# Where twelve dequantization steps and one value projection stand in the opening of a gated cross-attention and FFN kernel

## The diff under test

Two edits, both in tables. In `UNITS` the unit ("v", 7, 3) moves from in front of the three query units to behind them. In `UNIT_STEPS` the twelve bends of the opening are given to other units: v4, v5, v6, vx0, vx1, v7, k3, k4, k5, vx2, vx3, and the last unit, kx3. No bend stands behind a query unit or a block of transposes. The number of bends in the opening stays at twelve, so the attention and FFN positions get the same steps as before. The last of the first chunk's eight bends, and with it POOL's multiplication, moves from k3 to k4. The rounding of the fourth tile of query weights moves with v7.

```
@@ UNITS
-          ("vx", 0, 7), ("vx", 1, 0), ("x", 2, 1), ("x", 3, 2), ("v", 7, 3), ("q", 0, 4), ("q", 1, 5), ("q", 2, 6),
+          ("vx", 0, 7), ("vx", 1, 0), ("x", 2, 1), ("x", 3, 2), ("q", 0, 4), ("q", 1, 5), ("q", 2, 6), ("v", 7, 3),
           ("k", 3, 7)]
@@ UNIT_STEPS
-UNIT_STEPS = {u: 1 for u in range(NU - 13, NU - 1)}
+
+UNIT_STEPS = {u: 1 for u, unit in enumerate(UNITS + LEAD_UNITS) if u >= FIRST and unit[0] in ("v", "vx", "k")}
+UNIT_STEPS[NU - 1] = 1
```

## The computation

```
n = layernorm(x);  hidden = concat(context, n)          # keys and values see both
q = n @ Wq.T   (16 heads of 96);  k, v = hidden @ Wk.T, hidden @ Wv.T   (4 heads of 96)
x = x + tanh(g_xattn) * (softmax(q k^T / sqrt(96)) v) @ Wo.T
Wg, Wu, Wd = NF4_CODE[codes] * absmax                   # blocks of 64 codes share one absmax
n = layernorm(x)
x = x + tanh(g_ffn) * (silu(n @ Wg.T) * (n @ Wu.T)) @ Wd.T     # 1792 hidden units
```

## Where the time went without the edit

| | us |
|---|---|
| median of 3 runs | 440.89 (440.3 to 441.86) |
| profiled execution, its own time | 440.63 |
| span of that execution | 438.8 |
| PE busy | 420.1 (96%) |
| ACT busy | 283.0 (64%) |
| DVE busy | 249.0 (57%) |
| POOL busy | 173.7 (40%) |

### One profiled run, no edit

One profiled execution on the slowest core, in us unless ns is written; L12 is line 12 of the kernel. 1 busy time (PEld: TensorE's weight loads), 2 busy tenths in 40 slices (PEclk: granted clock), 3 DMA queues, 4 the chain that ended last, 5 costly groups with the idle time before them and its releaser, 6 DMA issues.

```text
span 438.8 us, 5352 instructions
## 1 busy us (share of the span) xinstructions
PE 420.1 (96%) x2008; PEld 331.6 (76%) x2008; DVE 249.0 (57%) x397; ACT 283.0 (64%) x275; POOL 173.7 (40%) x118
## 2 busy tenths in 40 slices
PE   5999799999999999999999799999998999999996
PEld 4999679766777777777777577666886898888884
DVE  3988367646464473564557946632479335964314
ACT  5366976297865756837757447699464589988210
POOL 5012123055743944926628608359452020330300
PEclk9999999999999999999999999999999999999999
DMA  8960100685365454468652615646546087400002
GB/s 279 332 203 2 49 0 26 236 246 136 83 200 122 155 164 139 145 138 286 200 127 92 206 27 163 216 102 224 105 148 212 13 320 247 142 3 0 0 1 96
DMA packets 24042, 61.27 MB, mean 140 GB/s; under 512 B 9296, under 2 KB 9552, under 8 KB 24016
## 3 DMA queue, kind: packets, MB, share of 16 engines
q1 hardware_dynamic: 24016, 60.93, 46.2%
HBM read 51.12 MB, written 9.73 MB: 139 GB/s over the span
## 4 chain that ended last, share of the span: by engine, by line
PE 78%; DVE 9%; DMA 7%; ACT 4%; issue 1%; SPq 0%
PE bank L594 16%; PE bank L482 15%; PE bank L484 14%; PE bank L483 14%; PE bank L560 5%; PE bank L580 5%; PE bank L576 5%; PE bank L577 5%; DMA wf_raw<-ffn_weights 2%; ACT code_in L710 2%; DVE wf L800 2%; DMA softmax_sums<-rden 1%; DMA wq_raw<-in_wq_t 1%; DMA den<-oS 1%; DVE negmax L831 1%
## 5 line engine op out<-in xcount | busy, mean ns | idle before, releaser
L710 ACT ACTIVATE code_in<-code_in 128x1536 f32<-128x1536 f32 (+1 forms) x112 | 166.2, 1485 | 1.3
L734 ACT ACTIVATE prob<-bank 128x1024 f32<-128x1024 f32 x48 | 48.9, 1019 | 64.8 <-PE bank L580 64.8
L594 PE MATMUL bank<-prob,v 128*97 128x512 f32 x192 | 89.9, 592 | 0.0
L831 DVE TENSOR_REDUCE negmax<-bank 128x1 fp32r<-128x768 f32 x64 | 61.1, 955 | 39.7 <-PE bank L560 39.3
L948 POOL TENSOR_TENSOR scale_in<-code_in,scale_in 128x1536 f32<-128x1536 f32 x11 | 38.5, 3502 | 80.0 <-ACT code_in L710 79.9
L482 PE MATMUL bank<-xT_hi,wf 128*128 128x256 f32 (+1 forms) x160 | 52.8, 330 | 1.0 <-issue 0.6
L560 PEld LDWEIGHTS bank<-kT,qT_hi 96*128 96x128 f32 x128 | 37.0, 313 | 21.0 <-DVE negmax L831 10.2
L484 PE MATMUL bank<-xT_hi,wf 128*128 128x256 f32 (+1 forms) x160 | 52.2, 326 | 0.0
L483 PE MATMUL bank<-xT_lo,wf 128*128 128x256 f32 (+1 forms) x160 | 52.1, 326 | 0.0
L560 PE MATMUL bank<-kT,qT_hi 96*128 96x512 f32 (+1 forms) x128 | 45.9, 441 | 6.2 <-DVE negmax L831 3.9
L594 PEld LDWEIGHTS bank<-prob,v 128*97 128x97 f32 x192 | 29.8, 163 | 27.9 <-issue 26.6
(11 more groups left out here) (104 smaller groups left out, 860.9 us busy)
## 6 DMA issues: line engine op xcount, KB each, us to landing
code_in<-in_codes SPq DMA_DIRECT2D x14, 768.0 KB, 5.7
scale_in<-in_absmax SPq DMA_DIRECT2D x28, 384.0 KB, 6.7
ffn_weights<-scale_in SPq DMA_DIRECT2D x11, 768.0 KB, 4.4
wf_raw<-ffn_weights SPq DMA_DIRECT2D x11, 768.0 KB, 7.1
wq_raw<-in_wq_t SPq DMA_DIRECT2D x24, 256.0 KB, 5.4
wo_raw<-in_wo_t SPq DMA_DIRECT2D x7, 768.0 KB, 5.4
rB<-softmax_sums SPq DMA_DIRECT2D x16, 192.0 KB, 3.7
ctx_raw<-in_ctx_t SPq DMA_DIRECT2D x8, 256.0 KB, 6.7
```

What stands on the lines that cost most here:

```text
L594: mm = pe.matmul(bank[0:HD + 1, 6, :], v[b][:, t, g, :], prob[:, k % RING, a, :], start=t == 0, stop=t == KT - 1)
L710: act.activation(src.bitcast(F32), src if j == 0 else src.bitcast(F32), ACT.Prelu, bias=bias, scale=scale, alpha=alpha).then_inc(bent, 1)
L734: act.activation(prob[:, k % RING], bank[:, bass.ts(k % 2, 2), :], ACT.Exp, scale=SCALE).then_inc(exp_done, 1)
L831: dve.tensor_reduce(negmax[:, n % 2, t:t + 1], bank[:, 4:6, :].rearrange("p a n -> p (a n)")[:, 0:KEYS], AX.X, ALU.max, negate=True).then_ ...
```

## Forecast, written ahead of the run

PE was taken to bound the kernel; gains of 2.50 (query wait), 1.64 (low clock), 0.58 and 0.28 (maximum waits), limited by the chain of 3.68, left 3.34: 440.63 - 3.34 = 437.3 us, range 435.5 to 439.3.

## On the chip

The edit hardly moved the run time (-0.48%).

The changed kernel takes 439.43 us in the median of 13 runs (436.87 to 440.22), beside 440.89 in 13 runs of the kernel before. The ratio is 0.9952, with a 95% interval from 0.9936 to 0.9968, so about 2.1 us are gained (1.4 to 2.8). The forecast was 3.34 us less than before, 437.3, in a range from 435.5 to 439.3; the median lies 0.13 above that range. The profiled execution took 436.87, with a span of 435.1; it is the fastest of the 13, and how the others differ from it is half of this document.

The account below looks back on a forecast made before the run.

Parts of the forecast that it names:

- The wait behind k3: PE idle 2.35 us before the first leading scores, as bends delay the query copies; removing it starts them 2.50 earlier.
- The chain of 3.68: In the opening, from a long key unit's end through ACT copy, DVE lo part and maximum to leading scores: 3.68 us.
- The sum of 3.34 for the opening: Fourth leading scores at 60.00 instead of 63.34; this gain of 3.34 us should pass to the end.
- 1.64 of it from the low clock: In k4, 3.3 us of clock at half pace would go, counted as 1.64 us gained.
- The clock falling once more behind the new waits: Rival in the opening: the new wait of 1.23 lowers the clock, costing some 1.65 us, time 438.9; chance 0.11.
- The late bend at kx3: At the opening's end, the last bend has no gap and delays the first exponential 1.0 us, at no cost.
- DVE beside POOL: POOL's multiplication overlaps k5's lo part; no hold taken, upper bound 0.94; rival, DVE held: 438.2, chance 0.05.
- The other low stretch: Clock at 0.66 from 250 to 255, costing 1.7 us, taken as untouched; rival that it goes: 435.6, chance 0.06.
- at most one: For k5's lo part: DVE and POOL don't block each other when DVE takes at most one SBUF input; no hold.

## Afterwards

### Why the prediction was right or wrong, point by point

The mechanism held in the opening. The forecast of 437.3 is near the profiled execution (436.87) partly by luck, as that was the fastest of 13; the typical execution was slower, with a low clock late in the kernel that the prediction took as given, and perhaps with less lost in the opening of the kernel before than it counted.

- **The wait behind k3 was ACT's bends between the query copies**: right in kind. The bends alone bring the whole opening; the order alone brings nothing. It was more bends than those between the copies, though: the chain of the kernel before has five in a row on ACT ahead of q2's copy (at 40.24, 42.10, 43.99, 46.00 and 48.19), and the first three stand behind x2, x3 and v7, ahead of the first query copy.
- **The chain of 3.68 sets the pace afterwards**: right. From the end of k3 to the second leading scores it is 53.11 - 49.43 = 3.68, and from the end of k5 (56.23 + 0.40) to the fourth 3.68 again. The waits are 0.58 and 1.21 against 0.57 and 1.23 forecast.
- **The sum of 3.34 for the opening**: right for the execution that it was made against, 14.20 - 10.88 = 3.32. As a gain between typical executions it was too large: where the kernel before keeps its full clock in the opening, it is 13.66 - 10.88 = 2.78.
- **1.64 of it from the low clock**: right as time lost by PE, too large as a price. It cost 0.54, since the maxima would have held PE anyway. The sum escaped this only because it was made along the chain to its end, not from the losses. The runs of the kernel before point the same way: on the chip of the run with the bends alone, four of its 16 executions are at 0.996, one low stretch less than most, and took 441.1 to 442.1, no less than the median of 441.0; which stretch they lack isn't known.
- **The clock falling once more behind the new waits** (one of the rivals): didn't happen. Its time of 438.9 is nearer to the measured median than the forecast is, but all seven profiles of the changed kernel have full clock there, and filling the waits changed nothing.
- **The late bend at kx3**: right, the first exponential is at 66.85 (66.7 forecast), and the second waits for PE by 0.79 (some 0.6).
- **DVE beside POOL**: right where it was priced. The lo part of k5 took 1.40 at 57.87, under POOL's multiplication (3.52 from 55.40).
- **The other low stretch, taken as given**: wrong, and this is the step that failed. The prediction said that nothing in the change touches it, kept its 1.7 us as a fixed term, and left only a chance that it goes. Behind the same wait, three of seven profiles of the changed kernel show it twice as long, at some 1.5 us each. If all eight executions of the result at 0.991 or 0.992 were such, that is 8/13 x 1.5 = 0.9 us on the mean, of the 1.2 by which the gain of 2.1 falls short of 3.34. Openings of the kernel before without a low stretch can take up to 0.56 more (3.34 - 2.78), and the spread ahead of 247 some of it; the shares weren't separated.

It isn't shown that the change makes the longer stretch more frequent, and only in that case does it explain the shortfall. The one profile of the kernel before has the short one. Of 40 executions of that kernel beside the experiments none is below 0.990, while the low stretch in the opening and the longer one near 250 together (1.65 + 3.4 us of some 439) would give less than 0.989; but one at 0.992, as 21 of them are, can be either the two short stretches or the longer one alone. What decides between one stretch and two is also open.

### What to carry to other kernels

In an engine that takes its list in order, long work without a deadline belongs behind steps that nobody waits for: of the same twelve bends, those ahead of and between the query copies cost some 3 us there, and behind other units nothing that PE had to wait for. Price such a move along the chain that ends last, not by adding up the losses in the profile, since one loss often covers another, as the waits for the maxima covered a low clock. And treat a low clock that follows a wait as something that varies between executions. Taking away the wait takes away the low clock behind it, as at 247, but another wait can still bring one, as at 334 in one of the runs.

### What the runs showed of the hardware that was not expected

- The same wait of PE brings different losses: 2.35 us was followed by a low stretch of about 3.4 us in one profile and by none in another. A wait of about 2.6 was followed by 3.4 us at 1.2 GHz in some profiles and 6.8 in others. A wait of 1.92 was followed by a low stretch in one profile and by none in another. Behind the waits of 0.58, 1.21 and 1.6 that recur in these profiles none was seen.
- Steps of DVE on a single column with two tensor inputs took 1.75 us beside POOL's 1.85 and 3.38 beside POOL's 3.44. With one input and a scalar column, those at 239.58 and 239.83 took 0.21 each beside POOL's 1.86. The Trainium skill (SBUF — State Buffer, Who interferes with whom) says that a DVE instruction contends with a GpSimd instruction that reads SBUF when both inputs come from SBUF; the two runs agree. The same section of the Trainium skill counts `tensor_scalar` among the operations that can take the shared ports in a faster mode, a case that the prediction's "at most one" passes over. The 128x512 step at 240.08 took 1.75 beside POOL's 1.86, against 0.55 in the changed kernel at 245.01, where POOL was idle, which fits that.
